# A LayerNorm's square root and an attention's reciprocals rewritten as Ln and Exp on ScalarE, in an eight-core RWKV block

## The chip, the cores and the metric

The kernel runs on the eight cores of one Trainium2 chip, each core with its own slice of the sequence and its own copy of the program. The metric is the device time of one execution in microseconds, taken on the slowest core. The engines are named as in the profile: PE (TensorE; PEld its weight loads), DVE (VectorE), ACT (ScalarE), POOL (GpSimd) and SP (SyncE).

## The reference

An input x of shape (2, 8192, 1024), float32. It is normalised, and goes through a LayerNorm (`ln0`) and four RWKV layers; the result is added to x, and a last feed-forward part (again with a LayerNorm) follows. What matters of it:

```python
def layernorm(x, w, b):
    m = jnp.mean(x, axis=-1, keepdims=True)
    v = jnp.var(x, axis=-1, keepdims=True)
    return (x - m) * lax.rsqrt(v + EPS) * w + b
...
for l in range(L):                      # L = 4
    h = layernorm(x, ln1_w[l], ln1_b[l]); hh = time_shift(h)
    ...                                 # xk, xv, xr: mixes of h and hh
    k, v = xk @ Wk[l].T, xv @ Wv[l].T
    sr = sigmoid(xr @ Wr[l].T)
    rwkv = sr * wkv(time_decay[l], time_first[l], k, v)
    x = x + rwkv @ Wo[l].T
    h = layernorm(x, ln2_w[l], ln2_b[l]); hh = time_shift(h)
    ...
    kv = square(relu(xk @ Wck[l].T)) @ Wcv[l].T
    x = x + sigmoid(xr @ Wcr[l].T) * kv
```

`wkv` is a running weighted mean over time: a numerator and a denominator follow a linear recurrence, and each step gives numerator / denominator. So every LayerNorm has one reciprocal square root per token, and every layer one division per token and channel.

## The kernel before

**Tiles.** A core holds 2240 tokens (some overlap with the neighbour's) as `xres` with channels on the 128 partitions (8 chunks, `NCH`) and tokens along the free dimension, in five tiles of 448 tokens (`ts`). A bf16 matmul is 128x128 weights by 128x448 tokens. For each of four layers and each of five tiles, `attn_tau` and then `cm_tau` run: 20 passes. Before them come ten LayerNorms (two for each tile, in the first loop of the body) and one for layer 0; after them `ffn_tau` runs for the five tiles.

**Weights.** Raw float32 weights come in 440 groups. `pump` (L313), on POOL's queue, loads a group into `wstage`, casts it into `wconv` (L326) and writes it to a cache in DRAM. It waits for its own DMAs and casts alone. Each layer has 104 groups, and SP fetches pairs of converted groups into the ring `wring` (L349) as PE frees the slots, again for every tile; a fetch waits for its pair to be converted.

**Order.** A `Builder` records, for each engine, its instructions in the order of the code, each with waits on semaphores. A wait for data that the same engine wrote is also a semaphore wait. So the order is that in which the Python code stands, and each engine takes its own in that order.

**LayerNorm.** `ln_front` (L395) makes a bf16 copy (L400) and the squares (L404) on ACT; PE sums both over the channels with a vector of ones (L416) into rows of 1x448; DVE makes mean and variance from them (L429 to L442); ACT takes the square root (L445); DVE a reciprocal (L448) and one Newton step for it (L450 to L456), then the row of the offset (L459). PE spreads both rows over the partitions (L466 and L471). `ln_back` then applies them on DVE (L489, L494), and ACT applies weight and bias (L533). There are 55 such LayerNorms: 11 ahead of the layers, 20 after the attention (`ln2`, called at the end of `attn_tau`), 19 for the next tile (`ln1`, called inside `cm_tau` after the fourth of 32 output groups of the first MLP projection, so that PE finds its matmuls between them), and 5 in `ffn_tau`.

**Attention of one tile.** PE projects K (8 groups of 8 matmuls), V and R. ACT makes exp(k) and exp(k + u) (L588, L593); DVE multiplies by v (L606, L613), runs the scans of numerator and denominator (L634, L644), adds the current token (L664, L669), takes eight reciprocals of the denominator `sdf` (L675), and multiplies (L689). ACT makes `srf`, the sigmoids of R (L684), in between. L694 makes `rwkv`, and the output projection of PE (64 matmuls, in the loop of L702; in the profile L387, as all projections) waits for it.

```python
            e_wkv = bld.op("dve", lambda q: q.tensor_tensor(
                snf[:, :, 0:ts], snf[:, :, 0:ts], sdf[:, :, 0:ts], ALU.mult),
                deps=R_sd.rd_deps() + R_sn.rd_deps() + R_sn.wr_deps())
```

The dependencies of a tile such as `R_sd` are the last write of each engine to it as a whole, not by chunk: L689 waits for the last reciprocal.

Of the kernel before, what the change touches and what calls it, by code (L numbers as in the profile page):

```python
# [8 lines left out]
AF = mybir.ActivationFunctionType  # L9
ALU = mybir.AluOpType  # L10

C = 1024
NCH = 8
# [25 lines left out]
def cv_idx(l, name):  # L39
    names = ["ln1_w", "ln1_b", "ln2_w", "ln2_b", "td", "tf",  # L40
             "tmk", "tmv", "tmr", "cmk", "cmr"]
    return 2 + 11 * l + names.index(name)
# [143 lines left out]
def build_program(n_layers=NLAYERS, with_prep=True, with_ffn=True,  # L186
# [17 lines left out]
    with es:  # L204
        def sb(name, shape, dt):
            return es.enter_context(nc.sbuf_tensor(name, shape, dt))
# [8 lines left out]
        sdf = sb("sdf", [128, NCH, ts + 1], F32)  # L215
# [14 lines left out]
        rows = sb("rows", [1, 4, ts], F32)  # L230
        epsr = sb("epsr", [1, 1], F32)

        bld = Builder(nc, es)
# [5 lines left out]
        def bp(base, c):  # L239
            return bpool[:, base + c * ts: base + (c + 1) * ts]  # L240

        def bp3(base, n=NCH):
            return bpool[:, base: base + n * ts].rearrange(
                "p (c t) -> p c t", c=n)
# [23 lines left out]
        R_sd = Region()  # L268
# [20 lines left out]
        for l in range(n_layers):  # L289
            e1 = bld.op("act", lambda q, l=l: q.activation(  # L290
                lam[:, l, :], cvec[:, cv_idx(l, "td"), :], AF.Exp),
                deps=[ev_cv])
# [4 lines left out]
                deps=[ev_cv])  # L297
# [97 lines left out]
        def ln_front(tau, dep_extra=()):  # L395
            t0 = tau * ts
            xt = xres[:, :, t0:t0 + ts]
            Rx = R_xres[tau]
            deps0 = Rx.rd_deps() + list(dep_extra)
            e_xb = bld.op("act", lambda q: q.activation(  # L400
                bp3(XB0), xt, AF.Copy), deps=deps0 + R_bp["xb"].wr_deps())
            Rx.did_read(e_xb)
            R_bp["xb"].did_write(e_xb)
            e_xsq = bld.op("act", lambda q: q.activation(  # L404
                dsq[:], xt, AF.Square), deps=deps0 + R_dsq.wr_deps())
            Rx.did_read(e_xsq)
            R_dsq.did_write(e_xsq)

            b0, d0 = banks.acquire(pin=True)
            b1, d1 = banks.acquire(pin=True)  # L410

            def mm_stats(q, bank, use_dsq):
                last = None
                for c in range(NCH):
                    mv = dsq[:, c, :] if use_dsq else bp(XB0, c)
                    last = q.matmul(banks.t[bank][0:1, 0:ts], ones1[:], mv,  # L416
                                    start=(c == 0), stop=(c == NCH - 1))
                return last
            e_s0 = bld.op("pe", lambda q, b0=b0: mm_stats(q, b0, False),
                          deps=d0 + [e_xb, ev_ones])  # L420
            banks.wrote(b0, e_s0)
            R_bp["xb"].did_read(e_s0)
            e_s1 = bld.op("pe", lambda q, b1=b1: mm_stats(q, b1, True),
                          deps=d1 + [e_xsq])
            banks.wrote(b1, e_s1)
            R_dsq.did_read(e_s1)

            rdeps = R_rows.wr_deps() + R_rows.rd_deps()
            e_rm = bld.op("dve", lambda q: q.tensor_scalar_mul(  # L429
                rows[:, 0, :], banks.t[b0][0:1, 0:ts], 1.0 / C),  # L430
                deps=rdeps + [e_s0])
            banks.read(b0, e_rm)
            e_rv = bld.op("dve", lambda q: q.tensor_scalar_mul(
                rows[:, 2, :], banks.t[b1][0:1, 0:ts], 1.0 / C),
                deps=rdeps + [e_s1])
            banks.read(b1, e_rv)
            banks.unpin(b0)
            banks.unpin(b1)
            e_msq = bld.op("dve", lambda q: q.tensor_tensor(
                rows[:, 1, :], rows[:, 0, :], rows[:, 0, :], ALU.mult),  # L440
                deps=[e_rm])
            e_var = bld.op("dve", lambda q: q.tensor_tensor(  # L442
                rows[:, 2, :], rows[:, 2, :], rows[:, 1, :], ALU.subtract),
                deps=[e_rv, e_msq])
            e_sq = bld.op("act", lambda q: q.activation(  # L445
                rows[:, 3, :], rows[:, 2, :], AF.Sqrt, bias=epsr[:]),
                deps=[e_var, ev_eps])
            e_rc = bld.op("dve", lambda q: q.reciprocal(  # L448
                rows[:, 1, :], rows[:, 3, :]), deps=[e_sq])
            e_nt = bld.op("dve", lambda q: q.tensor_tensor(  # L450
                rows[:, 2, :], rows[:, 3, :], rows[:, 1, :], ALU.mult),
                deps=[e_rc])
            e_n2 = bld.op("dve", lambda q: q.tensor_scalar(
                rows[:, 2, :], rows[:, 2, :], -1.0, 2.0, ALU.mult, ALU.add),
                deps=[e_nt])
            e_rstd = bld.op("dve", lambda q: q.tensor_tensor(  # L456
                rows[:, 1, :], rows[:, 1, :], rows[:, 2, :], ALU.mult),
                deps=[e_n2])
            e_brow = bld.op("dve", lambda q: q.scalar_tensor_tensor(  # L459
                rows[:, 0, :], rows[:, 0, :], -1.0, rows[:, 1, :],  # L460
                ALU.mult, ALU.mult), deps=[e_rstd])
            R_rows.did_write(e_brow)

            ba, da = banks.acquire(pin=True)
            bb, db = banks.acquire(pin=True)
            e_bca = bld.op("pe", lambda q, ba=ba: q.matmul(  # L466
                banks.t[ba][:, 0:ts], onesr[:], rows[:, 1, :],
                start=True, stop=True), deps=da + [e_rstd, ev_onesr])
            banks.wrote(ba, e_bca)
            R_rows.did_read(e_bca)  # L470
            e_bcb = bld.op("pe", lambda q, bb=bb: q.matmul(  # L471
                banks.t[bb][:, 0:ts], onesr[:], rows[:, 0, :],
                start=True, stop=True), deps=db + [e_brow, ev_onesr])
            banks.wrote(bb, e_bcb)
            R_rows.did_read(e_bcb)
            return dict(tau=tau, ba=ba, bb=bb, e_bca=e_bca, e_bcb=e_bcb)
# [72 lines left out]
        def ln_site(tau, site, mode, wvec=None, bvec=None, dep_extra=(),  # L549
                    ubuf="sn"):  # L550
            ctx = ln_front(tau, dep_extra)
            ln_back(ctx, site, mode, wvec, bvec, ubuf)
# [27 lines left out]
        def attn_tau(l, tau):  # L580
            t0 = tau * ts
            pump(3)
            for p in range(NCH):
# [6 lines left out]
                    deps=[ek_ev] + R_ek.wr_deps())  # L590
# [4 lines left out]
                    bias=cvec[:, cv_idx(l, "tf"), p:p + 1]),  # L595
                    deps=[ek_ev, ev_cv] + R_bp["xb"].wr_deps())
# [4 lines left out]
            for p in range(NCH):  # L601
# [20 lines left out]
                deps=R_state.rd_deps() + R_sn.wr_deps())  # L622
# [4 lines left out]
                deps=[e_ci] + R_sd.wr_deps())  # L627
# [3 lines left out]
            for p in range(NCH):  # L631
# [6 lines left out]
                              deps=[ekv_evs[p], e_cj] + ev_lam_all)  # L638
# [33 lines left out]
                R_bp["xb"].did_read(e_den)  # L672
                R_sd.did_write(e_den)
            for p in range(NCH):
                e_rc = bld.op("dve", lambda q, p=p: q.reciprocal(  # L675
                    sdf[:, p, 0:ts], sdf[:, p, 0:ts]),
                    deps=R_sd.rd_deps() + R_sd.wr_deps())
                R_sd.did_write(e_rc)
            for p in range(NCH):
# [6 lines left out]
                    deps=[ev_r] + R_srf.wr_deps())  # L686
# [4 lines left out]
                deps=R_sd.rd_deps() + R_sn.rd_deps() + R_sn.wr_deps())  # L691
# [4 lines left out]
                deps=[e_wkv] + R_srf.rd_deps() + R_rwkv.rd_deps()  # L696
# [5 lines left out]
            for cc in range(NCH):  # L702
# [10 lines left out]
                               deps=[ev_o] + Rx.wr_deps() + Rx.rd_deps())  # L713
                banks.read(bo, e_add)
                Rx.did_write(e_add)
            ctx2 = ln_front(tau)
            pump(3)
            return ctx2
# [171 lines left out]
        for l in range(n_layers):  # L890
            e0 = bld.op("dve", lambda q: q.memset(snst[:], 0.0),
                        deps=R_state.wr_deps())
# [3 lines left out]
                        deps=R_bcol.wr_deps() + R_bcol.rd_deps())  # L896
# [27 lines left out]
        if with_ffn:  # L924
            e2 = bld.op("dve", lambda q: q.memset(bcol2[:, 2:3, :], 0.0),
                        deps=R_bcol.wr_deps() + R_bcol.rd_deps())
# [112 lines left out]
```

How the kernel before makes its waits and increments, by code:

```python
            def body(q):  # L142
                for kind, waits, fn, qsem in items:
                    for sem, val in waits:
                        q.wait_ge(sem, val)
                    if kind == "op":
                        fn(q).then_inc(osem, 1)
                    elif kind == "dma":
                        fn(q).then_inc(qsem, 16)
```

## Time and profile before

| what | value |
|---|---|
| plain runs | 6717.75 and 7030.63 us (median 6874.19) |
| the profiled execution | 6710.27 us |
| its span on the slowest core (core 5) | 6708.7 us |
| spans of all cores | 6677.1 to 6708.7 us |
| mean granted TensorE clock | 0.780 to 0.782 |
| busy: PE, DVE, ACT, POOL | 3994.3, 3447.7, 1840.7, 1013.5 us |

The profiled execution is one run of the whole program. Its span goes from the first to the last instruction of a core. Busy times count instructions and not waits; the granted clock is a share of the full 2.4 GHz.

### The profile page before, as it was taken

The numbers are of one execution on the slowest core, as the hardware profiler recorded it, in microseconds if no ns is written. First come the engines' busy times: TensorE is split into PE (matmuls) and PEld (weight loads), VectorE is DVE, ScalarE is ACT, GpSimd is POOL, SyncE is SP. The second block draws the span as 40 slices with busy tenths as digits, with TensorE's granted clock in tenths as the row PEclk, the third lists the DMA queues.
The fourth block names the chain that finished last, engine by engine and source line by source line (L and its number), as shares of the span: only waits on it lengthen the run. The fifth ranks groups of instructions, "written<-read, shape, count | busy, mean of one in ns | idle before, by whom it ended". The sixth has DMA issues, their size and how long they took to land.

```text
span 6708.7 us, 62685 instructions; the slowest of 8 cores (6677.1 to 6708.7 us)
## 1 busy us (share of the span) xinstructions
PE 3994.3 (60%) x18700; PEld 1910.0 (28%) x18700; DVE 3447.7 (51%) x4264; ACT 1840.7 (27%) x2630; POOL 1013.5 (15%) x1332
## 2 busy tenths in 40 slices
PE   2236456648385665838467494774847658486455
PEld 0013223324142332314233241332413324143222
DVE  4574346463645646364563635546365463643545
ACT  2224031413133141313313132241322414133121
POOL 2332322232322323232300000000000000000000
PEclk6567778878696877869688796887968778698777
DMA  5346556656475665647542241322414223143232
GB/s 168 117 147 186 183 165 209 194 179 221 155 234 166 203 193 181 216 158 241 164 139 96 71 148 45 120 94 82 138 44 132 82 94 126 44 144 106 90 119 96
DMA packets 410469, 954.61 MB, mean 142 GB/s; under 512 B 31936, under 2 KB 42384, under 8 KB 410144
## 3 DMA queue, kind: packets, MB, share of 16 engines
q1 hardware_dynamic: 299344, 576.98, 26.6%
q0 software_dynamic: 100400, 355.26, 16.3%
q10 hardware_dynamic: 10400, 18.35, 0.8%
q8 instruction: 165, 2.70, 0.2%
q14 instruction: 160, 1.31, 0.1%
HBM read 825.95 MB, written 124.52 MB: 142 GB/s over the span
## 4 chain that ended last, share of the span: by engine, by line
PE 37%; DMA 24%; DVE 22%; POOL 7%; issue 6%; ACT 3%; DVEq 0%; POOLq 0%; SPq 0%; ACTq 0%
PE bank L387 33%; DMA wstage<-wsrc 22%; POOL wconv L326 5%; DVE sdf L675 5%; PE bank L416 3%; DVE bpool L566 2%; POOL wcache L330 2%; DMA wring<-wcache 2%; DVE sdf L644 2%; DVE snf L634 2%; ACT bpool L400 2%; DVE snf L494 1%; DVE rows L448 1%; ACT h L533 1%; DVE snf L489 1%
## 5 line engine op out<-in xcount | busy, mean ns | idle before, releaser
L387 PE MATMUL bank<-bpool,wring 128*128 128x448 bf16 x12480 | 2508.8, 363 | 775.5 <-DVE bpool L566 646.4
L387 PEld LDWEIGHTS bank<-bpool,wring 128*128 128x128 bf16 x12480 | 1242.8, 100 | 2061.1 <-issue 997.1
L387 PE MATMUL bank<-rwkv,wring 128*128 128x448 bf16 x1280 | 284.7, 390 | 1030.5 <-DVE rwkv L694 1030.5
L326 POOL CAST wconv<-wstage 128x1024 bf16<-128x1024 f32 x440 | 535.2, 1216 | 2116.7 <-DMA wstage<-wsrc 2116.7
L566 DVE SCALAR_TENSOR_TENSOR bpool<-dsq,cvb,h 128x448 bf16<-128x448 bf16 x880 | 626.0, 716 | 89.7 <-DVE bpool L566 4.1
L400 ACT ACTIVATE bpool<-xres 128x3584 bf16<-128x3584 f32 x55 | 175.1, 3184 | 1574.0 <-DVE xres L709 1319.1
L793 DVE TENSOR_TENSOR sdf<-rwkv,bank 128x448 f32<-128x448 bf16 x160 | 99.3, 621 | 796.1 <-PE bank L387 796.0
L935 POOL DMA_DIRECT2D out<-xres x5 | 4.3, 852 | 3310.4 <-issue 2938.8
L675 DVE RECIPROCAL sdf<-sdf 128x448 f32<-128x448 f32 x160 | 472.6, 2953 | 16.9 <-DVE sdf L675 0.5
L542 DVE COPY bcol<-h 128x8 bf16<-128x8 bf16 x45 | 9.1, 202 | 916.2 <-ACT h L533 915.7
L387 PEld LDWEIGHTS bank<-rwkv,wring 128*128 128x128 bf16 x1280 | 134.5, 106 | 1180.7 <-issue 1086.9
L416 PE MATMUL bank<-bpool,ones 128*1 128x448 bf16 x440 | 172.2, 571 | 423.1 <-ACT bpool L400 423.1
L466 PE MATMUL bank<-rows,onesr 1*128 1x448 f32 x110 | 100.5, 1014 | 474.6 <-DVE rows L456 474.6
L588 ACT ACT_TABLE_LOAD x20 | 25.7, 1283 | 1087.5 <-PE bank L387 1087.5
L494 DVE TENSOR_TENSOR snf<-snf,bank 128x448 f32<-128x448 f32 x440 | 273.6, 622 | 89.4 <-PE bank L471 48.3
L533 ACT ACTIVATE h<-snf,cvs 128x448 bf16<-128x448 f32 x320 | 213.1, 750 | 384.4 <-DVE h L520 384.4
L489 DVE TENSOR_TENSOR snf<-xres,bank 128x448 f32<-128x448 f32 x440 | 270.7, 615 | 81.0 <-PE bank L466 81.0
L429 DVE TENSOR_SCALAR rows<-bank 1x448 f32<-1x448 f32 x55 | 33.6, 612 | 493.2 <-PE bank L416 493.2
L330 POOL DMA_DIRECT2D wcache<-wconv x440 | 238.7, 542 | 259.8 <-POOL wconv L326 237.0
L387 PE MATMUL bank<-srf,wring 128*128 128x448 bf16 x1280 | 274.7, 358 | 0.0
L387 PE MATMUL bank<-ekf,wring 128*128 128x448 bf16 x1280 | 268.3, 352 | 0.0
L387 PE MATMUL bank<-ekvf,wring 128*128 128x448 bf16 x1280 | 268.3, 352 | 0.0
(81 smaller groups left out, 4222.9 us busy)
## 6 DMA issues: line engine op xcount, KB each, us to landing
wring<-wcache SPq DMA_DIRECT2D x1100, 512.0 KB, 4.2
wstage<-wsrc POOLq DMA_DIRECT2D x440, 512.0 KB, 4.6
wcache<-wconv POOLq DMA_DIRECT2D x440, 256.0 KB, 2.4
xres<-x ACTq DMA_DIRECT2D x5, 1792.0 KB, 26.5
snf<-x ACTq DMA_DIRECT2D x5, 1792.0 KB, 9.0
out<-xres POOLq DMA_DIRECT2D x5, 1792.0 KB, 6.8
cvs<-cvec SPq DMA_DIRECT2D x1, 192.0 KB, 2.5
```

Of the source, the lines that this page charges most:

```text
L326: ev_cvt = bld.op("gps", lambda q, s=s: q.tensor_copy(wconv[:, s, :], wstage[:, s, :]), deps=cdeps)
L330: q.dma_start(wc_h[g], wconv[:, s, :]),
L387: last = q.matmul(banks.t[bank][:, 0:ts], ap, moving_fn(j), start=(j == 0), stop=(j == nacc - 1))
L400: e_xb = bld.op("act", lambda q: q.activation(bp3(XB0), xt, AF.Copy), deps=deps0 + R_bp["xb"].wr_deps())
L416: last = q.matmul(banks.t[bank][0:1, 0:ts], ones1[:], mv, start=(c == 0), stop=(c == NCH - 1))
L489: e1 = bld.op("dve", lambda q, c=c, ba=ba: q.tensor_tensor(u[:, c, :], xt[:, c, :], banks.t[ba][:, 0:ts], ALU.mult), deps=udeps + [ctx["e_ ...
L494: e2 = bld.op("dve", lambda q, c=c, bb=bb: q.tensor_tensor(u[:, c, :], u[:, c, :], banks.t[bb][:, 0:ts], ALU.add), deps=[e1, ctx["e_bcb"]])
L533: e3 = bld.op("act", lambda q, c=c: q.activation(h[:, c, 1:ts + 1], u[:, c, :], AF.Identity, bias=cvec[:, bvec, c:c + 1], scale=cvec[:, wv ...
L566: q.scalar_tensor_tensor(bp(base, c), dsq[:, c, :], cvb[:, row, c:c + 1], h[:, c, 0:ts], ALU.mult, ALU.add),
L634: q.tensor_tensor_scan(snf[:, p, 1:ts + 1], lam_b, ekvf[:, p, :], snst[:, p:p + 1], ALU.mult, ALU.add),
L644: q.tensor_tensor_scan(sdf[:, p, 1:ts + 1], lam_b, ekf[:, p, :], sdst[:, p:p + 1], ALU.mult, ALU.add), deps=[e_sn])
L675: e_rc = bld.op("dve", lambda q, p=p: q.reciprocal(sdf[:, p, 0:ts], sdf[:, p, 0:ts]), deps=R_sd.rd_deps() + R_sd.wr_deps())
```

## The change

Two places. In `ln_front`, the function of L445 becomes Ln, and one ACTIVATE, Exp with scale -0.5, makes the reciprocal square root from it as exp(-0.5 ln(v + eps)); the reciprocal of DVE and its Newton step (four DVE operations) are gone. In `attn_tau`, the eight reciprocals of DVE become eight Ln and then eight Exp with scale -1.0 on ACT, in place on `sdf`, as exp(-ln d). They stand in the code before the loop with the sigmoids of R.

```diff
             e_sq = bld.op("act", lambda q: q.activation(
-                rows[:, 3, :], rows[:, 2, :], AF.Sqrt, bias=epsr[:]),
+                rows[:, 3, :], rows[:, 2, :], AF.Ln, bias=epsr[:]),
                 deps=[e_var, ev_eps])
-            e_rc = bld.op("dve", lambda q: q.reciprocal(
-                rows[:, 1, :], rows[:, 3, :]), deps=[e_sq])
-            e_nt = bld.op("dve", lambda q: q.tensor_tensor(
-                rows[:, 2, :], rows[:, 3, :], rows[:, 1, :], ALU.mult),
-                deps=[e_rc])
-            e_n2 = bld.op("dve", lambda q: q.tensor_scalar(
-                rows[:, 2, :], rows[:, 2, :], -1.0, 2.0, ALU.mult, ALU.add),
-                deps=[e_nt])
-            e_rstd = bld.op("dve", lambda q: q.tensor_tensor(
-                rows[:, 1, :], rows[:, 1, :], rows[:, 2, :], ALU.mult),
-                deps=[e_n2])
+            e_rstd = bld.op("act", lambda q: q.activation(
+                rows[:, 1, :], rows[:, 3, :], AF.Exp, scale=-0.5),
+                deps=[e_sq])
...
             for p in range(NCH):
-                e_rc = bld.op("dve", lambda q, p=p: q.reciprocal(
-                    sdf[:, p, 0:ts], sdf[:, p, 0:ts]),
+                e_l1 = bld.op("act", lambda q, p=p: q.activation(
+                    sdf[:, p, 0:ts], sdf[:, p, 0:ts], AF.Ln),
+                    deps=R_sd.rd_deps() + R_sd.wr_deps())
+                R_sd.did_write(e_l1)
+            for p in range(NCH):
+                e_rc = bld.op("act", lambda q, p=p: q.activation(
+                    sdf[:, p, 0:ts], sdf[:, p, 0:ts], AF.Exp, scale=-1.0),
                     deps=R_sd.rd_deps() + R_sd.wr_deps())
                 R_sd.did_write(e_rc)
```

ACT's queue in an attention tile before, from the last exponentials of K (`ekf`, `bpool`) over the sigmoids of R (`srf`) to the statistics and the row of the second LayerNorm:

```order
L588 ACTIVATE ekf<-bank 128x448
L593 ACTIVATE bpool<-bank,cvs 128x448
L684 ACTIVATE srf<-bank 128x448 x8
L400 ACTIVATE bpool<-xres 128x3584
L404 ACTIVATE dsq<-xres 128x3584
L445 ACTIVATE rows<-rows,epsr 1x448
L533 ACTIVATE h<-snf,cvs 128x448 x8
```

The same piece of ACT's queue in the changed kernel, whose lines after L448 have smaller numbers (L580 and L585 are the old L588 and L593, L681 is L684, L525 is L533):

```order
L580 ACTIVATE ekf<-bank 128x448
L585 ACTIVATE bpool<-bank,cvs 128x448
L667 ACTIVATE sdf<-sdf 128x448 x8
L672 ACTIVATE sdf<-sdf 128x448 x8
L681 ACTIVATE srf<-bank 128x448 x8
L400 ACTIVATE bpool<-xres 128x3584
L404 ACTIVATE dsq<-xres 128x3584
L445 ACTIVATE rows<-rows,epsr 1x448
L448 ACTIVATE rows<-rows 1x448
L525 ACTIVATE h<-snf,cvs 128x448 x8
```

The sixteen new ACTIVATEs stand ahead of the sigmoids of R, and the Exp of the LayerNorm's row behind its Ln.

DVE's queue from the last sum of the denominator over the product `rwkv` to the row operations of the second LayerNorm, before:

```order
L669 TENSOR_TENSOR sdf<-sdf,bpool 128x448
L675 RECIPROCAL sdf<-sdf 128x448 x8
L689 TENSOR_TENSOR snf<-snf,sdf 128x8x448
L694 TENSOR_TENSOR rwkv<-snf,srf 128x3584
L709 TENSOR_TENSOR xres<-xres,bank 128x448 x8
L429 TENSOR_SCALAR rows<-bank 1x448
L433 TENSOR_SCALAR rows<-bank 1x448
L439 TENSOR_TENSOR rows<-rows 1x448
L442 TENSOR_TENSOR rows<-rows 1x448
L448 RECIPROCAL rows<-rows 1x448
L450 TENSOR_TENSOR rows<-rows 1x448
L453 TENSOR_SCALAR rows<-rows 1x448
```

and in the changed kernel:

```order
L661 TENSOR_TENSOR sdf<-sdf,bpool 128x448
L686 TENSOR_TENSOR snf<-snf,sdf 128x8x448
L691 TENSOR_TENSOR rwkv<-snf,srf 128x3584
L706 TENSOR_TENSOR xres<-xres,bank 128x448 x8
L429 TENSOR_SCALAR rows<-bank 1x448
L433 TENSOR_SCALAR rows<-bank 1x448
L439 TENSOR_TENSOR rows<-rows 1x448
L442 TENSOR_TENSOR rows<-rows 1x448
L451 SCALAR_TENSOR_TENSOR rows<-rows 1x448
L481 TENSOR_TENSOR snf<-xres,bank 128x448
```

Both reciprocals and the Newton step are gone from DVE; its next operation in either place waits for ACT.

## Rows read from the trace of the kernel before

**Rows 1.** The page of the kernel before: engines' busy time, and the chain that ended last

```profile
PE 3994.3 (60%) x18700; PEld 1910.0 (28%) x18700; DVE 3447.7 (51%) x4264; ACT 1840.7 (27%) x2630; POOL 1013.5 (15%) x1332
...
PE bank L387 33%; DMA wstage<-wsrc 22%; POOL wconv L326 5%; DVE sdf L675 5%; PE bank L416 3%; DVE bpool L566 2%; POOL wcache L330 2%; DMA wring<-wcache 2%; DVE sdf L644 2%; DVE snf L634 2%; ACT bpool L400 2%; DVE snf L494 1%; DVE rows L448 1%; ACT h L533 1%; DVE snf L489 1%
```

**Rows 2.** Waits of PE, 780 to 6708 us: engine, line, releaser: us, times, longest

```profile
PE bank L387 <- DVE rwkv L694: 977.7, 19, 53.7
PE bank L387 <- DVE bpool L566: 597.1, 24, 27.1
PE bank L466 <- DVE rows L456: 366.9, 42, 9.4
PE bank L416 <- ACT bpool L400: 211.7, 42, 9.0
PE bank L387 <- DMA wring<-wcache: 51.5, 44, 3.0
```

**Rows 3.** PE in order of time: start us, us, instructions [idle before, releaser]

```profile
2242.11 2.30 PE L387 MATMUL bank<-bpool,wring 128*128 128x448 bf16 x8 [2.16 <-DMA wring<-wcache]
...
2246.82 1.68 PE L387 MATMUL bank<-ekf,wring 128*128 128x448 bf16 x8
...
2339.18 13.64 PE L387 MATMUL bank<-rwkv,wring 128*128 128x448 bf16 x64 [52.85 <-DVE rwkv L694]
2357.19 3.15 PE L416 MATMUL bank<-bpool,ones 128*1 128x448 bf16 x8 [4.37 <-ACT bpool L400]
...
2372.28 1.83 PE L466 MATMUL bank<-rows,onesr 1*128 1x448 f32 x2 [9.27 <-DVE rows L456]
...
2426.14 1.82 PE L466 MATMUL bank<-rows,onesr 1*128 1x448 f32 x2 [8.00 <-DVE rows L456]
```

**Rows 4.** DVE in order of time, same tile, before the output projection

```profile
2305.83 24.35 DVE L675 RECIPROCAL sdf<-sdf 128x448 f32<-128x448 f32 x8
2330.29 3.89 DVE L689 TENSOR_TENSOR snf<-snf,sdf 128x3584 f32<-128x3584 f32 x1
2334.28 4.54 DVE L694 TENSOR_TENSOR rwkv<-snf,srf 128x3584 bf16<-128x3584 f32 x1
```

**Rows 5.** PE in order of time, end of the first tile; SP's waits, 400 to 780 us

```profile
771.36 3.15 PE L387 MATMUL bank<-bpool,wring 128*128 128x448 bf16 x8 [19.80 <-DMA wring<-wcache]
...
779.33 36.48 PE L387 MATMUL bank<-bpool,wring 128*128 128x448 bf16 x192
...
SPq L145 <- DMA wcache<-wconv: 88.9, 14, 8.3
```

**Rows 6.** ACT and DVE in order of time, rows of the second LayerNorm

```profile
2366.36 0.67 ACT L445 ACTIVATE rows<-rows,epsr 1x448 f32<-1x448 f32 x1
...
2371.38 0.61 DVE L456 TENSOR_TENSOR rows<-rows 1x448 f32<-1x448 f32 x1
```

**Rows 7.** ACT: groups by line and form (xcount, busy us, mean ns), then order of time

```profile
L751 ACT ACTIVATE ekf<-ekf 128x448 bf16<-128x448 bf16 x160 | 92.4, 577 | 14.7
...
L445 ACT ACT_TABLE_LOAD x26 | 33.4, 1283 | 126.6 <-DVE rows L442 126.6
...
L513 ACT ACTIVATE xres<-snf,cvs 128x448 f32<-128x448 f32 x40 | 26.7, 749 | 90.9 <-DVE snf L494 90.9
...
2403.72 0.55 ACT L747 ACTIVATE bpool<-bank 128x448 bf16<-128x448 f32 x1 [12.72 <-PE bank L387]
2404.36 0.58 ACT L751 ACTIVATE bpool<-bpool 128x448 bf16<-128x448 bf16 x1
...
2475.49 5.32 ACT L533 ACTIVATE h<-snf,cvs 128x448 bf16<-128x448 f32 x8
2480.82 1.28 ACT L774 ACT_TABLE_LOAD   x1
2482.12 5.38 ACT L774 ACTIVATE rwkv<-bank 128x448 bf16<-128x448 f32 x8
```

**Rows 8.** The chain that ended last, in order of time: start us, us, what

```profile
2219.42 7.02 DMA wring<-wcache
```

## The prediction

> **What bounds the kernel now.** I read the page first. PE is busy 60% of the span and no engine is near full [rows 1], so the kernel is not held by one engine's throughput; it alternates between stretches in which PE streams weights and stretches in which PE stands still. The second view is therefore PE's own waits. After 780 us, PE stands 977.7 us for the product `rwkv` of DVE (19 waits, 51.5 us each), 597.1 us for the mixed inputs of DVE, 366.9 us in 42 waits at the matmul of L466, which spreads a row of the LayerNorm, and 211.7 us for the statistics' inputs from ACT; only 51.5 us in 44 waits are for weights from DRAM [rows 2]. The first and third are what the change touches. The third view is PE in order of time in one tile of a layer [rows 3]: it stands 52.85 us before the output projection, 9.27 us before L466 of the second LayerNorm, and 8.00 us before L466 of the next tile's first LayerNorm, which lies in the middle of the MLP's projections. Each of these is time of the whole core, because PE is in order and what follows needs it.
>
> The fourth view is DVE behind the 52.85 us: eight reciprocals take 24.35 us (3.04 us apiece), then L689 and L694 follow at once [rows 4]. They start when the scans and sums are done. PE has long finished the projection of r by then (its 192 matmuls of K, V and R end 52.85 us before the output projection starts), and nothing of DVE or PE runs beside them.
>
> The chain that ended last needs care. It puts 22% of the span on the transfer of raw weights (`wstage<-wsrc`) [rows 1], as if the conversion of weights on POOL were the bound of the first third. But PE's waits for weights after 780 us are 51.5 us [rows 2]. Before 780 us it is different: at the end of the first tile of layer 0, PE gets 32 matmuls' worth of weights and stands 19.80 us for the next, and SP, which fetches them, stands 88.9 us in 14 waits for converted weights between 400 and 780 us [rows 5]. The conversion on POOL waits for nothing of the compute engines, so the point 771 us, where the last of these waits ends, stays where it is however fast the work before it gets.
>
> **The change, part by part.** In the LayerNorm rows, ACT's Sqrt becomes Ln, and DVE's reciprocal and three small operations give way to one Exp on ACT. From the end of the Sqrt (2366.36 + 0.67 = 2367.03) the old path runs to the end of L456 (2371.38 + 0.61 = 2371.99): 4.96 us [rows 6]. The new one is one Exp of 1x448. The trace has an ACTIVATE of 448 elements from SBUF to SBUF with immediate operands at 577 ns (L751), and it starts 0.09 us after the end of the ACTIVATE it depends on (2403.72 + 0.55 to 2404.36) [rows 7]. So 0.67 us, and the saving is 4.96 - 0.67 = 4.29, say 4.3 us per LayerNorm. The hand-over to PE I take as the same from ACT as from DVE. The second row, which L471 needs, is still made on DVE, by one operation of the size of L456 (0.61 us) [rows 6]; it lies beside L466's own 1.83 us [rows 3]. Late next at this place is L466 itself.
>
> In the attention, the eight DVE reciprocals become eight Ln and eight Exp of 128x448 on ACT. Each waits for the one before on the same tile, so a step is 0.577 + 0.09 = 0.67 us and sixteen are 10.7 us. The upper bound of a step is the float32 ACTIVATE of L513, 749 ns with two pointer operands [rows 7], plus 0.09: 13.4 us for sixteen. The lower bound is 0.55 + 0.09, the ACTIVATE that reads PSUM [rows 7], 10.2 us. I take 10.7: same number of elements, same memory, same kind of operands.
>
> What is queued behind them matters. The Ln wait for DVE's last sum, and ACT is in order: the eight sigmoids of r (L684), which now run while DVE scans, move behind the sixteen. After the last Exp ACT needs a table load (1.28 us) and eight sigmoids, and the like set in the MLP (L774) takes 5.38 us for eight, with the load starting right behind the ACTIVATE before it [rows 7]. L694 needs the sigmoids. Meanwhile DVE does L689 (3.89 us), which is covered. So from the start of the old reciprocals to L694: before, 2334.28 - 2305.83 = 28.45 us [rows 4]; after, 10.7 + 1.3 + 5.4 + 0.1 = 17.5 us. The saving is 11.0 us per tile, not the 24.35 - 10.7 = 13.7 that the reciprocals alone would give. PSUM doesn't hold PE up: r's eight results take all eight banks, and the output projection, which reuses them, waits for `rwkv` anyway.
>
> The load right behind its predecessor is weighed against a rule. The Trainium skill, "ScalarE: Activation LUTs", section "What ACT_TABLE_LOAD costs", gives a switch of sets 1283 ns and about 1380 ns of drain. The trace agrees on the 1283 ns and shows no drain (L533 ends at 2480.81, the load starts at 2480.82, the sigmoids at 2482.12). By the page the one switch that this change brings onto the path would cost 1.4 us more, 19 times, and the sum would be 6347 us instead of 6320.
>
> How many table loads there are depends on whether Ln and Exp are in one set. Before, L445 has 26 loads in 55 uses [rows 7]: Sqrt needs one after a sigmoid, none where the last special function was a Sqrt. If one set holds Ln and Exp, the count is nearly unchanged: the load at the tile's first Exp serves the Ln and Exp too.
>
> How often does each saving count? Of 55 LayerNorms, 42 have their wait at L466 after 780 us and of 20 tiles 19 [rows 2]. The other 13 LayerNorms and one tile lie before 771 us; their 13 x 4.3 + 11 = 67 us turn into longer waits for converted weights, and I cost them at nothing. If that cover is not there, they add 67 us of gain. After 771 us: 42 x 4.3 = 181 us and 19 x 11.0 = 209 us, together 390 us.
>
> One term I set at zero. The gap at L466 of the interleaved LayerNorm shrinks from 8.0 to 3.7 us. After a gap PE's matmuls run for some microseconds at up to twice their time, as at 1.2 instead of 2.4 GHz: eight of L416 take 3.15 us after a gap of 4.37 us, and eight took 2.30 us after one of 2.16 us, where full speed is 1.68 us [rows 3]. A gap of 3.7 lies between the two, so I expect no better clock; the other end is about 2.5 us at 18 places, 45 us of gain.
>
> Sum against the profiled execution's own time, 6710.3 us (span 6708.7 and 1.6 around it): 6710.3 - 390 = 6320 us. The two plain runs are 6717.75 and 7030.63; the forecast is for executions like the profiled one, which is 0.1% below the lower and 2.4% below their median.
>
> **Rivals.** (a) Two table sets. If Ln comes from one set and Exp from another, every LayerNorm has a load before its Exp (42 x 1.28 = 54), the interleaved ones one more before Ln (18 x 1.28 = 23), and the attention two (19 x 2.57 = 49): 126 us back, 6446 us. For it: the 26 loads at L445 [rows 7], which show that a special function of another set costs a load each time it takes turns with one. Against: nothing in the trace, since it has no Ln. The Trainium skill, same page, section "Table sets: the hidden batching unit", names a set with both exp and ln and says that ln followed by exp takes one load; by that rule this rival falls.
>
> (b) The chain is right. If conversion on POOL really sets the pace up to 2219 us, where the chain leaves it [rows 8], only what lies behind is gained: 14 tiles x 11.0 and 14 + 13 + 5 LayerNorms x 4.3 = 154 + 138 = 292 us, 6418 us. For it: the 22% [rows 1]. Against: PE's 51.5 us of weight waits [rows 2].
>
> (c) Slower. If each added ACTIVATE brought a table load of its own, the sixteen steps would be 16 x 1.95 = 31.2 us and the whole 38.0 against 28.45, a loss of 9.5 x 19 = 181 us, and the LayerNorms would gain 42 x 3.0 - 18 x 1.28 = 103 us only: 6788 us. The point from which it decides is a step of about 1.8 us. Against: the eight Ln stand in a row, and so do the eight Exp, and in the trace eight sigmoids in a row need one load (L774) [rows 7].
>
> (d) The early savings are not swallowed: 6253 us.
>
> **How the numbers follow.** Forecast 0.70, (a) 0.14, (b) 0.07, (d) 0.05, (c) or worse 0.02, something that leaves the time where it was 0.02. Bounds of the forecast's own costs: the clock gives -45, the dearer step +52 in the attention and +7 in the LayerNorms. The range from 6240 to 6460 takes these, (d) and (a). A measurement of this kernel tells about 2% from no change; all cases but the last two are faster by 4% or more: faster 0.95, within 2% 0.03, slower 0.02.
>
> **What would show it.** Right: no reciprocal on DVE; sixteen ACTIVATEs of 0.58 us, 0.67 apart, behind the last L669; then load, sigmoids, L694; PE's wait for `rwkv` 11 us shorter (about 40.5 us each), at L466 from 8.7 to 4.4 us; the weight waits before 771 us longer by 67 us, with that point unmoved. Wrong: more than one ACT_TABLE_LOAD more per tile, a step near 0.84 us, PE waiting for weights in later tiles, or a matmul stream slower than 190 ns.

## The result and the profile after

The changed kernel takes 0.9387 of the time of the kernel before, 95% interval 0.9373 to 0.9401: 6.1% faster. The profiled execution of it took 6300.96 us (span 6299.4), against 6710.27 of the kernel before; 6320 was forecast, in a range from 6240 to 6460. Executions in which the cores of a die ran at a lower granted clock are left out of all comparisons; where a run below has no interval, too few are left for one, and its ratio is that of the means of the times given.

Read with the rows of before beside it, the page shows DVE down from 3447.7 to 2725.0 us and ACT up from 1840.7 to 2052.0, PE busy as long as it was [rows 1]:

```profile
PE 3989.3 (63%) x18700; PEld 1906.6 (30%) x18700; DVE 2725.0 (43%) x3884; ACT 2052.0 (33%) x3003; POOL 1024.2 (16%) x1332
```

The waits of PE from 759 us on (engine, line, releaser: us in total, times, longest) answer to [rows 2]:

```profile
PE bank L387 <- DVE rwkv L691: 763.8, 19, 41.6
PE bank L387 <- DVE bpool L558: 599.6, 24, 27.1
PE bank L416 <- ACT bpool L400: 211.3, 42, 9.0
PE bank L458 <- ACT rows L448: 189.7, 42, 5.2
PE bank L387 <- DMA wring<-wcache: 58.4, 59, 2.7
```

The wait for `rwkv` fell from 977.7 to 763.8 us (213.9 less, 11.3 in each of 19 tiles), that of the spreading matmul (now L458) from 366.9 to 189.7 (177.2 less, 4.2 in each of 42). Together 391.1 us. The other three waits moved by 7 us at most (weights, 51.5 to 58.4): no new wait of that size stands behind the two that shrank.

The same tile as in [rows 4] on DVE, in order of time (start us, us, instruction, idle before it and releaser):

```profile
2174.86 0.61 DVE L661 TENSOR_TENSOR sdf<-sdf,bpool 128x448 f32<-128x448 f32 x1
2186.35 3.89 DVE L686 TENSOR_TENSOR snf<-snf,sdf 128x3584 f32<-128x3584 f32 x1 [10.88 <-ACT sdf L672]
2193.32 3.89 DVE L691 TENSOR_TENSOR rwkv<-snf,srf 128x3584 bf16<-128x3584 f32 x1 [3.08 <-ACT srf L681]
```

and on ACT:

```profile
2175.56 5.26 ACT L667 ACTIVATE sdf<-sdf 128x448 f32<-128x448 f32 x8 [42.36 <-DVE sdf L661]
2180.91 5.26 ACT L672 ACTIVATE sdf<-sdf 128x448 f32<-128x448 f32 x8
2186.19 1.28 ACT L681 ACT_TABLE_LOAD   x1
2187.49 2.62 ACT L681 ACTIVATE srf<-bank 128x448 bf16<-128x448 f32 x4
2190.53 2.62 ACT L681 ACTIVATE srf<-bank 128x448 bf16<-128x448 f32 x4 [0.43 <-ACT srf L681]
```

From the end of the last L661 to the start of L691 there are now 17.85 us, against 28.45 from the old first reciprocal to L694: 10.6 less. The eight Ln take 5.26 us and the eight Exp 5.26, 0.67 us a step; the load starts when the last Exp is over, and L691 waits 3.08 us more for the sigmoids after L686 has ended. The product is covered, the sigmoids are not. PE's wait shrank by 11.3 us and not by 10.6 because L691 itself is shorter than the old L694: 3.89 us against 4.54 in the two tiles shown, and over all tiles (before, then after):

```profile
L694 DVE TENSOR_TENSOR rwkv<-snf,srf 128x3584 bf16<-128x3584 f32 x20 | 84.3, 4214 | 2.1
```

```profile
L691 DVE TENSOR_TENSOR rwkv<-snf,srf 128x3584 bf16<-128x3584 f32 x20 | 77.8, 3892 | 56.6 <-ACT srf L681 56.6
```

The old one follows L689 at once, the new one stands idle first; no run here shows why that makes a difference.

The row of the LayerNorm on ACT, which answers to [rows 6]:

```profile
2223.30 1.28 ACT L445 ACT_TABLE_LOAD   x1 [4.11 <-DVE rows L442]
2224.60 0.67 ACT L445 ACTIVATE rows<-rows,epsr 1x448 f32<-1x448 f32 x1
2225.36 0.58 ACT L448 ACTIVATE rows<-rows 1x448 f32<-1x448 f32 x1
```

Table loads by line (xcount, busy us and mean ns, idle before them):

```profile
L445 ACT ACT_TABLE_LOAD x25 | 32.1, 1283 | 118.5 <-DVE rows L442 118.5
...
L681 ACT ACT_TABLE_LOAD x20 | 25.7, 1283 | 0.4
L771 ACT ACT_TABLE_LOAD x20 | 25.7, 1283 | 0.6 <-PE bank L387 0.3
L580 ACT ACT_TABLE_LOAD x19 | 24.4, 1283 | 1131.5 <-PE bank L387 1131.5
```

L445 has 25 loads where it had 26 [rows 7], and neither the Exp of L448 nor the Ln and Exp of the attention (L667, L672) has one. Ln and Exp come from one set.

The end of the first tile on PE, and the waits of SP for converted weights from 400 to 780 us, which answer to [rows 5]:

```profile
594.61 3.15 PE L387 MATMUL bank<-bpool,wring 128*128 128x448 bf16 x8 [7.06 <-DMA wring<-wcache]
...
750.83 3.14 PE L387 MATMUL bank<-bpool,wring 128*128 128x448 bf16 x8 [19.24 <-DMA wring<-wcache]
...
758.82 36.52 PE L387 MATMUL bank<-bpool,wring 128*128 128x448 bf16 x192
```

```profile
SPq L145 <- DMA wcache<-wconv: 157.7, 26, 8.2
```

PE gets there earlier and starves longer: after its first long wait for weights it resumes at 594.61 us, SP's waits have grown from 88.9 to 157.7 us, and the last starved stretch ends at 758.82 us on this core, where it was 779.33 on the core of the earlier profile. The two profiles are of different cores, so I took all eight: the output projection of the second tile starts at 855.5 us on average before and at 833.0 after. Of these 22.5 us, 11.3 are that tile's own saving in the attention; 11.2 us are what all the work before it has brought. And 391.1 + 11.2 = 402.3 us is the whole: the mean span of the eight cores fell from 6692.1 to 6289.4, by 402.7. (The cores differ by up to 30 us in the first of these starts, so the agreement to 0.4 us is closer than the parts warrant.)

### The profile page after: what moved, and what is told of

It reads as the page before. It is cut to its first block, busy times and chain, and to the rows that moved or that the text cites. A ratio compares the mean times of both kernels' runs of the same rounds, so it can differ in the third digit from the quotient of the medians.

```text
span 6299.4 us, 62678 instructions; the slowest of 8 cores (6270.3 to 6299.4 us)
## 1 busy us (share of the span) xinstructions
PE 3989.3 (63%) x18700; PEld 1906.6 (30%) x18700; DVE 2725.0 (43%) x3884; ACT 2052.0 (33%) x3003; POOL 1024.2 (16%) x1332
## 4 chain that ended last, share of the span: by engine, by line
PE 38%; DMA 26%; DVE 15%; ACT 7%; POOL 7%; issue 6%; DVEq 0%; SPq 0%; POOLq 0%; ACTq 0%
PE bank L387 34%; DMA wstage<-wsrc 22%; POOL wconv L326 5%; DMA wring<-wcache 3%; PE bank L416 3%; DVE bpool L558 2%; DVE sdf L636 2%; DVE snf L626 2%; POOL wcache L330 2%; ACT bpool L400 2%; DVE snf L486 1%; ACT h L525 1%; DVE snf L481 1%; ACT sdf L667 1%; DVE sdf L661 1%
## 5 line engine op out<-in xcount | busy, mean ns | idle before, releaser
L558 DVE SCALAR_TENSOR_TENSOR bpool<-dsq,cvb,h 128x448 bf16<-128x448 bf16 x880 | 632.0, 723 | 88.9 <-DVE dsq L547 3.1
L416 PE MATMUL bank<-bpool,ones 128*1 128x448 bf16 x440 | 171.4, 569 | 424.0 <-ACT bpool L400 424.0
L580 ACT ACT_TABLE_LOAD x19 | 24.4, 1283 | 1131.5 <-PE bank L387 1131.5
L667 ACT ACTIVATE sdf<-sdf 128x448 f32<-128x448 f32 x160 | 92.3, 577 | 841.5 <-DVE sdf L661 828.7
L525 ACT ACTIVATE h<-snf,cvs 128x448 bf16<-128x448 f32 x320 | 212.5, 748 | 281.5 <-DVE h L512 281.5
L458 PE MATMUL bank<-rows,onesr 1*128 1x448 f32 x110 | 97.8, 990 | 240.0 <-ACT rows L448 240.0
```

The costliest lines, as they stand in the source:

```text
L416: last = q.matmul(banks.t[bank][0:1, 0:ts], ones1[:], mv, start=(c == 0), stop=(c == NCH - 1))
L525: e3 = bld.op("act", lambda q, c=c: q.activation(h[:, c, 1:ts + 1], u[:, c, :], AF.Identity, bias=cvec[:, bvec, c:c + 1], scale=cvec[:, wv ...
L558: q.scalar_tensor_tensor(bp(base, c), dsq[:, c, :], cvb[:, row, c:c + 1], h[:, c, 0:ts], ALU.mult, ALU.add),
L667: e_l1 = bld.op("act", lambda q, p=p: q.activation(sdf[:, p, 0:ts], sdf[:, p, 0:ts], AF.Ln), deps=R_sd.rd_deps() + R_sd.wr_deps())
```

## The experiments

**One part alone.** The LayerNorm's part only: the changed kernel with the reciprocals put back into the attention.

```diff
-            for p in range(NCH):      # Ln of sdf, on ACT
-            for p in range(NCH):      # Exp of it, on ACT
+            for p in range(NCH):
+                e_rc = bld.op("dve", lambda q, p=p: q.reciprocal(
+                    sdf[:, p, 0:ts], sdf[:, p, 0:ts]), ...)
```

> Only the LayerNorm rows use Ln and Exp; the attention keeps its eight reciprocals on DVE. Theory of the prediction: only the 42 LayerNorms behind the first tile count, 4.3 us each (4.2 measured in the changed kernel: 366.9 to 189.7 us of waits at the spreading matmul), 180 us plus at most 20 us at the first tile's end: ratio to the kernel before 0.970 to 0.973. Rival, all 55 count: 236 us, 0.965. Rival, the gains of the two parts overlap (the sum of both parts alone is not the sum of the whole): 0.960 or lower, or 0.985 or higher.

Measured, from one execution: 6521.13 us, against 6715.80 to 6744.33 of the kernel before (four, mean 6725.2): 0.970, 204 us.

The attention's part only: the changed kernel with Sqrt, reciprocal and Newton step put back into `ln_front`.

> Only the attention's reciprocals become Ln and Exp; the LayerNorm keeps Sqrt, reciprocal and Newton step. Theory: 19 tiles at 11.0 to 11.3 us, 209 to 214 us plus at most 20 us: ratio 0.965 to 0.969. Table loads stay at four per tile (Sqrt, first Exp, two sigmoids), since Ln comes while the set of the first Exp is loaded. Rival, one ACT_TABLE_LOAD more ahead of the Ln, because with no Ln in the LayerNorm another set is chosen: 1.3 us less per tile, 0.970 or more, and 20 loads more in the trace.

Measured, from one execution: 6509.80 us: 0.968, 215 us. In its profile the wait for `rwkv` is 804.8 us in 20 waits (764.2 in the 19 behind 780 us, as in the changed kernel), and there are four table loads per tile, with 26 at L445 and none at the Ln: the rival with one more load is out. For each part there is one execution, and the four of the kernel before span 28 us, so either figure can be some 15 us off; but 204 + 215 = 419 us is the whole's 0.061 x 6725 = 412 us within that. The mean span over the eight cores scatters less (6695.6 to 6705.8 in those four, mean 6700.9) and gives 193.9 and 211.3 us, together 405.2, where both changes together give 413.0 (6700.9 less 6287.9, the mean of the changed kernel's executions). The parts add, they don't compete. By the times the LayerNorm's part lies 4 us above the top of what was expected, by the spans inside it, and by both well short of the 236 of "all 55 count".

**The early part undone.** The old formulas in the first 13 LayerNorms and in the attention of the first tile of layer 0.

```diff
+            lnc["n"] += 1
+            if lnc["n"] <= 13:
+                ...                   # Sqrt, reciprocal, Newton step
+            else:
                 ...                   # Ln, Exp
...
+            if l == 0 and tau == 0:
+                ...                   # eight reciprocals on DVE
+            else:
                 ...                   # Ln, Exp
```

> The changed kernel with the old formulas put back in the first 13 LayerNorms and in the attention of the first tile, that is, in all the work ahead of the point at which PE stands for converted weights. Theory (the conversion on POOL sets that point): the 67 us are swallowed in waits for weights, the time is the changed kernel's, ratio 0.9387 within 0.003 (about 20 us at most, which the changed kernel reached that point earlier). Rival (all work counts): 67 us more, ratio 0.949. In the trace PE's waits for weights before 780 us fall from 113 to some 50 to 70 us.

Measured: 0.9397, interval 0.9357 to 0.9437 (6315.38 and 6324.11 us). 67 us of work were put back ahead of the first tile's end, and the time rose by 0.001, some 7 us, which the intervals do not tell from zero. PE's wait for weights before 780 us, in the changed kernel and here:

```profile
PE bank L387 <- DMA wring<-wcache: 112.9, 7, 19.2
```

```profile
PE bank L387 <- DMA wring<-wcache: 57.2, 6, 18.6
```

112.9 us of starving have become 57.2, and on average over the eight cores 110.4 have become 47.5: the work came back in the place of waiting. The output projection of the second tile starts at 843.7 us on average over the cores, 10.7 us later than in the changed kernel; by the scatter of the cores that difference is uncertain by some 4 us. The mean spans of whole executions differ by 14.5 us (6302.4 against 6287.9). So of the 67 us some 11 count (7 to 15 by these figures) and some 56 are swallowed. The rival in which all work counts (0.949) is out. The conversion of weights does set the pace up to here.

**The sigmoids first.** The changed kernel with the loop of L681 recorded ahead of the two loops of Ln and Exp.

```diff
+            for p in range(NCH):
+                br, dr = banks.acquire()
+                ...                   # projection of R and its sigmoid
             for p in range(NCH):
                 e_l1 = ...            # Ln
             for p in range(NCH):
                 e_rc = ...            # Exp
-            for p in range(NCH):
-                br, dr = banks.acquire()
-                ...
```

> The changed kernel with the loop of R's sigmoids recorded ahead of the Ln and Exp, so that ACT makes them while DVE scans. Theory (the sixteen ACTIVATEs put the sigmoids on the path): the load and the 5.4 us of sigmoids leave it, but the product of L686 (3.9 us) comes onto it and a table load of 1.28 us ahead of the first Ln: 6.7 + 0.1 against 3.9 + 1.3 + 0.1 us, 1.4 us less per tile, 28 us, ratio 0.934. Rival (the load can be made while ACT waits for DVE, so it is hidden): 2.8 us per tile, 0.931. Rival (sigmoids cost nothing where they are): 0.9387.

Measured: 0.9309, interval 0.9279 to 0.9338 (6256.90, 6257.94 and 6265.78 us), 52 us better than the changed kernel by the ratios, where 28 were expected; the mean spans over the cores give 43 us (6287.9 to 6245.4), and PE's waits below 44. ACT in one tile, in order of time:

```profile
2160.16 0.55 ACT L671 ACTIVATE srf<-bank 128x448 bf16<-128x448 f32 x1 [0.97 <-PE bank L387]
2178.88 1.28 ACT L677 ACT_TABLE_LOAD   x1 [18.18 <-DVE sdf L661]
2180.18 5.27 ACT L677 ACTIVATE sdf<-sdf 128x448 f32<-128x448 f32 x8
2185.54 5.26 ACT L682 ACTIVATE sdf<-sdf 128x448 f32<-128x448 f32 x8
...
2226.14 0.67 ACT L445 ACTIVATE rows<-rows,epsr 1x448 f32<-1x448 f32 x1 [4.39 <-DVE rows L442]
2226.90 0.58 ACT L448 ACTIVATE rows<-rows 1x448 f32<-1x448 f32 x1
```

The sigmoids are done 18 us before the load. The load stands at the Ln and starts only when the Ln could (18.18 us idle before it, until the last sum of DVE), so the rival of the hidden load is out, although its 0.931 is the number measured: that came about in another way. PE's waits and the loads by line say which:

```profile
PE bank L387 <- DVE rwkv L691: 743.5, 19, 40.9
...
PE bank L458 <- ACT rows L448: 165.7, 42, 5.1
```

```profile
L677 ACT ACT_TABLE_LOAD x20 | 25.7, 1283 | 356.0 <-DVE sdf L661 356.0
...
L445 ACT ACT_TABLE_LOAD x5 | 6.4, 1283 | 23.0 <-DVE rows L442 23.0
```

The wait for `rwkv` fell from 763.8 to 743.5 us, 1.07 us a tile (1.4 expected; L691, which follows L686 at once again, takes 4.25 us on average here, 0.35 more than in the changed kernel). The other half is at the spreading matmul, 189.7 to 165.7 us: 24.0 us, and L445 has 5 loads instead of 25. With the sigmoids first, the last special functions of the attention are Ln and Exp, and the Ln of the second LayerNorm finds its tables in place: 19 loads of 1.28 us less on the path are 24.4 us. My expectation had counted the load that the new order adds, not the one that it takes away 35 us later.

**Ln and Exp beside the scans.** The denominator is completed chunk by chunk right behind its scan, and Ln and Exp of a chunk wait for that chunk alone.

```diff
                 e_sd = ...                        # scan of chunk p
+                e_den = bld.op("dve", lambda q, p=p: q.tensor_tensor(
+                    sdf[:, p, 0:ts], sdf[:, p, 0:ts], bp(XB0, p),
+                    ALU.add), deps=[e_sd] + R_bp["xb"].rd_deps())
...
                 e_l1 = ...AF.Ln),
-                    deps=R_sd.rd_deps() + R_sd.wr_deps())
+                    deps=[den_evs[p]])
                 e_rc = ...AF.Exp, scale=-1.0),
-                    deps=R_sd.rd_deps() + R_sd.wr_deps())
+                    deps=[e_l1])
```

> The changed kernel, but the sum of the denominator is taken chunk by chunk right behind its scan, and Ln and Exp of a chunk wait for that chunk alone, so that ACT works beside DVE's scans; the sigmoids stay behind them. Theory (the reciprocals cost time only because all sixteen stand behind the last sum): from the end of V's products to L694's start 47.9 us become 21.3 (scans) + 4.3 + 0.5 + 4.3 + 3.9 + some hand-overs = 35.2 us, with the last Exp, load and sigmoids ending at 34.6; 12.7 us less per tile, 19 tiles, 241 us: ratio 0.903. Rival (ACT's steps and table load stay on the path, or DVE's scans slow down beside ACT): 0.920 or more.

Measured: 6086.85, 6112.67 and 6129.32 us against 6713.78 and 6736.70 of the kernel before: 0.908. DVE at the end of the attention:

```profile
2115.87 1.21 DVE L646 TENSOR_TENSOR sdf<-sdf,bpool 128x448 f32<-128x448 f32 x1
2117.00 1.14 DVE L627 TENSOR_TENSOR_SCAN snf<-lam,snst,ekvf 128x448 f32<-128x448 f32 x1
2118.24 1.15 DVE L637 TENSOR_TENSOR_SCAN sdf<-lam,sdst,ekf 128x448 f32<-128x448 f32 x1
2119.49 0.62 DVE L646 TENSOR_TENSOR sdf<-sdf,bpool 128x448 f32<-128x448 f32 x1
...
2120.38 5.20 DVE L663 TENSOR_TENSOR snf<-snf,dsq 128x448 f32<-128x448 f32 x8
2125.69 3.89 DVE L686 TENSOR_TENSOR snf<-snf,sdf 128x3584 f32<-128x3584 f32 x1
2129.69 4.54 DVE L691 TENSOR_TENSOR rwkv<-snf,srf 128x3584 bf16<-128x3584 f32 x1
```

DVE no longer waits: behind the last sum (L646) come two copies, the eight sums of the numerator, L686 and L691, with no idle time. The reciprocals have gone from the path altogether. PE's waits:

```profile
PE bank L387 <- DVE rwkv L691: 549.2, 19, 31.3
...
PE bank L458 <- ACT rows L448: 191.3, 42, 5.7
```

549.2 us against 763.8, 11.3 us a tile against 12.7 expected. The numerator's sums cost 5.20 us in a row where they had 0.54 apiece between the others, and some of the sums of the denominator took 1.2 us instead of 0.6; The first is 0.9 us a tile, the second 0.4 (694 ns a sum on average against 642), and L691 at 4.25 us against 3.89 another 0.35: together about the 1.4 us that are missing, and 0.3 more. The rival (0.920 or more) is out.

**Both.** The last kernel with the sigmoids of R ahead.

> As chunked, with the sigmoids of R recorded ahead of Ln and Exp. Two theories of what the place of the sigmoids is worth. One (they cost only where the product waits for them): nothing is left to gain in the attention, 0.903. Other (their table set: when Ln and Exp are the last special functions of the attention, the Ln of the second LayerNorm finds its set loaded, 1.28 us less on the path in 19 tiles, as the run with the sigmoids first showed, where L445 had 5 loads and not 25): 24 us more, ratio 0.899; PE's waits at the spreading matmul 24 us shorter than in chunked.

Measured: 6053.02, 6063.71 and 6068.99 us: 0.901, between 0.903 and 0.899, so the ratio alone does not choose between the two theories (and both numbers started from 0.903 for the run before, which gave 0.908). PE's waits do:

```profile
PE bank L387 <- DVE rwkv L691: 548.0, 19, 30.6
...
PE bank L458 <- ACT rows L448: 166.0, 42, 5.1
```

The wait for `rwkv` is the same as in the run before (548.0 against 549.2 us): the place of the sigmoids is worth nothing there any more. The wait of the spreading matmul is 25.3 us shorter, the 19 loads again (L445 has 5). The second theory holds. This is the best of the kernels here, 10% under the kernel before and 4% under the changed one.

**A swap of tables forced.** The changed kernel with a Sqrt of one number between the Ln and the Exp of the LayerNorm's row.

```diff
+            e_tq = bld.op("act", lambda q: q.activation(
+                tset[:], epsr[:], AF.Sqrt), deps=[e_sq])
             e_rstd = bld.op("act", lambda q: q.activation(
                 rows[:, 1, :], rows[:, 3, :], AF.Exp, scale=-0.5),
-                deps=[e_sq])
+                deps=[e_tq])
```

> The changed kernel with one Sqrt of a single number put between the Ln and the Exp of every LayerNorm's row, which forces ACT's tables to another set and back: two table loads more on the path, as in the rival with two sets, but surely. It adds nothing to what is computed. By the rows (1.28 us a load, no gap in front of it when the ACTIVATE before it has ended, 0.2 us for the tiny Sqrt and two hand-overs of 0.09 us): 2.9 to 3.0 us more per LayerNorm, 42 of them count, 124 us: 0.957 of the kernel before; PE's wait at the spreading matmul rises from 4.4 to 7.3 us. By the Trainium skill (ScalarE: Activation LUTs, What ACT_TABLE_LOAD costs: a drain of about 1.38 us with each load): 5.7 us, 240 us, 0.974.

Measured, from one execution: 6446.51 us against 6727.57 to 6733.25 (three): 0.958. The row of one LayerNorm on ACT, and PE's wait:

```profile
2322.05 0.67 ACT L446 ACTIVATE rows<-rows,epsr 1x448 f32<-1x448 f32 x1 [5.04 <-DVE rows L443]
2322.79 1.28 ACT L449 ACT_TABLE_LOAD   x1
2324.09 0.20 ACT L449 ACTIVATE tset<-epsr 1x1 f32<-1x1 f32 x1
2324.36 1.28 ACT L451 ACT_TABLE_LOAD   x1
2325.66 0.58 ACT L451 ACTIVATE rows<-rows 1x448 f32<-1x448 f32 x1
```

```profile
PE bank L461 <- ACT rows L451: 307.1, 42, 8.1
```

From the start of the first added load to the start of the Exp there are 2.87 us. The first load starts 0.07 us after the end of the Ln, the second 0.07 us after that of the tiny Sqrt. PE's wait rose from 189.7 to 307.1 us, 2.80 for each of the 42. This prices the swap of tables that the rival with two sets (a) feared. It is not that rival itself, which had other places: one load in each LayerNorm's row, one more before the Ln of the interleaved ones, and two in the attention.

## Why the prediction was right

**The sum.** Forecast: 42 x 4.3 = 181 us and 19 x 11.0 = 209 us, 390 in all. Measured in PE's waits: 177.2 and 213.9, 391.1. The two runs with one part each gave 204 and 215 us, both with what they gain ahead of 780 us. That 390 and 391.1 agree to a microsecond is in part luck: a LayerNorm gave 4.2 us and not 4.3, and of a tile's 11.3 us in the attention only 10.6 are the new stretch (11.0 forecast), the rest is the shorter L691, which the forecast did not have. Between the profiled executions the time fell by 409.3 us.

**The step of 0.67 us.** It came from an ACTIVATE of another kind of data (bfloat16, L751) and from one pair's hand-over [rows 7]. It holds to 0.01 us for float32. The upper bound from L513, with its two pointer operands, was not needed. Rival (c), a load for each added ACTIVATE, is out: L667 and L672 have none.

**The sigmoids on the path.** The forecast gave 17.5 us for the new stretch and took the sigmoids into it; 17.85 were measured (the sigmoids took 5.66 us from the first to the last, with a gap of 0.43 in their middle, where 5.4 were taken), and the run with the sigmoids first showed that moving them away takes 1.07 us a tile off the wait for `rwkv`. The estimate of the reciprocals alone (13.7 us a tile) would have been 46 us off.

**One set for Ln and Exp.** Rival (a) fell, as the Trainium skill had it ("ScalarE: Activation LUTs", section "Table sets: the hidden batching unit"); the trace agrees with 25 loads at L445 and none at the Exp. Its price, 126 us by the rows, was for loads in other places than those of the forced swap and was not measured as such; that run's 2.8 us per LayerNorm agree with the 1.28 us a load on which the price was built. That its time, 6446.51 us, is the rival's 6446 is chance.

**No drain.** The forecast took the loads at 1.28 us each from [rows 7], where the Trainium skill ("ScalarE: Activation LUTs", section "What ACT_TABLE_LOAD costs") has 1.28 and about 1.38 of drain. Measured: L681's load starts 0.02 us after the last Exp and its sigmoids 0.02 us after the load, and the forced swap cost 2.8 us for two loads and a tiny ACTIVATE, where 5.7 is the estimate from that section of the Trainium skill. Where the two differ here, the measurement decides; the sum by the section, 6347, lay further off.

**What is swallowed.** The forecast costed the early 67 us at nothing, and rival (d) at all of it. Measured: some 11 us of them count. This is the term that was off: 0 against 11 us, and it makes most of the difference between 390 and 402.7. The forecast's reason was that the conversion waits for nothing of the compute engines, so that its end at 771 us could not move, and that PE's waits for weights would grow by 67 us. They grew by 53 on average over the cores (57.1 to 110.4 us before 780 us; 68.3 to 112.9 on the profiled cores), and the end moved: the second tile's output projection starts at 833.0 us with the new formulas, at 843.7 with the old ones in the early part, and at 843.6 with the forced swaps (36 us of early work more). It did not move in proportion: 36 us of work and 67 us give the same start, and the run with the sigmoids first, which has no more early work than the changed kernel, starts at 836.9. Why the conversions end earlier when PE arrives earlier was not tested, and the cause stays open. A guess that no run here tests: the conversion and the filling of the ring both move their data by DMA, and when the ring is read changed.

**The chain.** Rival (b), the chain taken at its word up to 2219 us, gives 6418 us and is out: it would have left tiles 1 to 5 without gain. The early part undone shows that the chain's word, conversion, holds up to the end of the first tile; the gain of 380.2 us behind the second tile's output projection (402.7 less 22.5) shows that it does not hold beyond.

**The clock.** The term set at zero, with 45 us of gain as its other end, was about zero. In all 18 interleaved LayerNorms behind 780 us the pair of matmuls at L458 still takes 1.82 or 1.83 us, as the pair at L466 did, and PE was busy for 3989.3 us against 3994.3. But the length of the gap does not settle the clock: the gap of 3.65 us had both outcomes within the LayerNorms at the start, from the same releaser:

```profile
100.76 1.82 PE L458 MATMUL bank<-rows,onesr 1*128 1x448 f32 x2 [3.65 <-ACT rows L448]
...
159.11 0.98 PE L458 MATMUL bank<-rows,onesr 1*128 1x448 f32 x2 [3.65 <-ACT rows L448]
```

The granted clock is 0.50 of full speed (1.2 GHz) in the first of these stretches and 1.00 (2.4 GHz) in the second. Ahead of either gap PE did the same sixteen matmuls of L416. On average over all 110 at L458 one took 990 ns, against 1014 before: most stayed slow. The mean granted clock rose from 0.78 to 0.80 without making the long streams of matmuls any faster: 192 of them take 36.5 us as before.

## What to carry to other kernels

Price a step that is moved to another engine with what stands behind it in that engine's order: here ACT had time for sixteen more ACTIVATEs, but they took eight sigmoids and a table load onto the path with them. The order of special functions on ACT decides not only whether a load is on the path at that place but which set is loaded at the next critical one, 35 us later; the two were worth about the same here (20 and 24 us). And ask whether the work moved needs to wait for the whole tile: the same Ln and Exp, chunk by chunk beside the scans, took another 214.6 us off the wait for `rwkv`, as much as the change itself had (213.9).

## What the runs showed of the hardware that was not expected

- An ACTIVATE of 128x448 takes 577 ns from float32 to float32 in SBUF just as from bfloat16 to bfloat16, and Ln and Exp take the same. A dependent one starts 0.09 us after the end of the last.
- A table load starts within 0.07 us of the end of the ACTIVATE before it, but not ahead of the semaphore of the ACTIVATE it serves: in the run with the sigmoids first it stood 18.18 us idle, and then took its 1.28 us on the path.
- The same product on DVE (L694, later L691, 128x3584) takes 3.89 us on average where DVE stood idle before it (changed kernel) and 4.12 to 4.25 where it follows its predecessor at once (4.21 before the change, 4.25 with the sigmoids first and chunk by chunk, 4.12 with both). The cause is open.
- After one and the same gap of 3.65 us, PE's next matmuls ran at the higher clock (granted 1.00, 0.98 us for the pair) in one LayerNorm and at the lower (0.50, 1.82 us) in another.
